# Where the small chain of statistics runs: from VectorE to ScalarE for all batches but the last

**Profiler page.** One profiled execution on the slowest core, in us unless ns is written; L12 is line 12 of the kernel. 1 busy time (PEld: TensorE's weight loads), 2 busy tenths in 40 slices (PEclk: granted clock), 3 DMA queues, 4 the chain that ended last, 5 costly groups with the idle time before them and its releaser, 6 DMA issues.

```text
span 1425.4 us, 47360 instructions
## 1 busy us (share of the span) xinstructions
PE 1317.9 (92%) x21610; PEld 1014.9 (71%) x21610; DVE 1142.8 (80%) x1435; ACT 471.9 (33%) x812; POOL 345.4 (24%) x156
## 2 busy tenths in 40 slices
PE   4989999999999999987458999999999999999997
PEld 3667776767677676766356778878777787877776
DVE  6898999999999999954115877877787787778787
ACT  0112454535353534441102333333333333333322
POOL 0000000000000000010013444444444444444443
PEclk9999999999999999998777999999999999999999
DMA  7889756656665656497978999999999999999997
GB/s 294 330 310 298 272 208 249 233 205 232 237 225 210 251 224 221 179 380 270 363 289 292 425 395 425 409 411 418 406 424 396 423 417 408 409 405 388 394 411 296
DMA packets 90202, 464.45 MB, mean 326 GB/s; under 512 B 24804, under 2 KB 32100, under 8 KB 38932
## 3 DMA queue, kind: packets, MB, share of 16 engines
q1 hardware_dynamic: 64804, 314.69, 58.2%
q10 hardware_dynamic: 25200, 146.75, 25.4%
HBM read 314.94 MB, written 146.28 MB: 324 GB/s over the span
## 4 chain that ended last, share of the span: by engine, by line
PE 53%; DVE 37%; DMA 5%; issue 3%; SPq 0%; POOL 0%; ACT 0%; DVEq 0%; POOLq 0%
PE ps_o L940 33%; DVE t L576 17%; DVE lh L583 16%; PE ps_o L957 10%; PE ps_h L927 4%; DMA lh<-weights 3%; DMA lh<-xt 2%; PE ps_f L907 1%; PE ps_gram L740 1%; DVE lh L570 1%; PE ps_aw L756 1%; PE ps_x L804 1%; PE ps_aw L764 0%; DMA xr<-x 0%; PE ps_x L793 0%
## 5 line engine op out<-in xcount | busy, mean ns | idle before, releaser
L673 DVE SCALAR_TENSOR_TENSOR ot<-ps_o,bias,hi 128x256 f32<-128x256 f32 (+1 forms) x768 | 380.9, 565 | 139.5 <-ACT hi L1101 139.5
L940 PE MATMUL ps_o<-lohi,wlh 128*128 128x256 f32 x2048 | 478.8, 386 | 5.6 <-issue 2.8
L940 PEld LDWEIGHTS ps_o<-lohi,wlh 128*128 128x128 f32 x2048 | 379.4, 190 | 88.6 <-issue 38.1
L469 POOL TENSOR_TENSOR lohi<-xr 128x1024 f32<-128x1024 f32 x128 | 304.1, 2376 | 451.5 <-DVE lohi L663 451.5
L1101 ACT ACTIVATE hi<-ps_o,bias 128x256 f32<-128x256 f32 (+1 forms) x384 | 181.8, 545 | 437.8 <-PE ps_o L957 437.8
L740 PEld LDWEIGHTS ps_gram<-lh 128*64 128x64 f32 x7552 | 235.2, 139 | 81.6 <-issue 50.6
L740 PE MATMUL ps_gram<-lh 128*64 128x65 f32 x7552 | 251.8, 224 | 37.4 <-DVE lh L583 32.6
L576 DVE TENSOR_TENSOR t<-lh 128x2048 f32<-128x2048 f32 x118 | 264.8, 2285 | 17.0 <-DMA lh<-xt 14.9
L583 DVE TENSOR_TENSOR lh<-t 128x2048 f32<-128x2048 f32 x118 | 265.4, 2291 | 6.1
L439 POOL TENSOR_TENSOR rstd<-var,table 128x1 f32<-128x1 f32 x16 | 35.0, 2190 | 594.8 <-DVE var L494 594.8
L663 DVE TENSOR_TENSOR lohi<-xr 128x1024 f32<-128x1024 f32 x128 | 155.5, 1215 | 10.2 <-DMA xr<-x 10.2
(11 more groups left out here) (93 smaller groups left out, 632.4 us busy)
## 6 DMA issues: line engine op xcount, KB each, us to landing
lh<-xt SPq DMA_DIRECT2D x128, 1024.0 KB, 6.9
xr<-x SPq DMA_DIRECT2D x128, 1024.0 KB, 9.9
out<-ot ACTq DMA_DIRECT2D x127, 1024.0 KB, 12.1
lh<-weights SPq DMA_DIRECT2D x16, 2048.0 KB, 19.0
a_scr<-wlh ACTq DMA_DIRECT2D x16, 256.0 KB, 6.5
lh<-a_scr SPq DMA_DIRECT2D x16, 256.0 KB, 6.7
f_scr<-fo ACTq DMA_DIRECT2D x15, 256.0 KB, 14.9
spec_scr<-spec SPq DMA_DIRECT2D x7, 512.0 KB, 5.2
```

Source lines behind the costliest of these rows:

```text
L469: pool.tensor_tensor(lohi[n % LOHI][:, 1, :, :], v[:, :, 0, :], v[:, :, 1, :], ALU.subtract).then_inc(hi_ready, 1)
L673: ins = dve.scalar_tensor_tensor(ot[n % OUT][:, r, j, :], ps_o[p % PAIRS][:, at, 0, :], bias3[:, 0, b:b + 1], hi[p % 2][:, at, :], ALU.add ...
L940: ins = pe.matmul(ps_o[p % PAIRS][:, 2 * bank:2 * bank + 2, s, :], wlh3[:, b, s, :], lohi[n % LOHI][:, s, 4 * h + 2 * bank:4 * h + 2 * ban ...
```

**Timings so far.**

| | before |
|---|---|
| median of 3 runs | 1424.18 us (1421.71 to 1425.61) |
| profiled execution | 1427.4 us, span 1425.4 us |
| TensorE busy | 1317.9 us, 92% of the span |
| VectorE busy | 1142.8 us, 80% |
| ScalarE busy | 471.9 us, 33% |
| GpSimd busy | 345.4 us, 24% |
| chain that ended last | VectorE 37% (L576 17%, L583 16%), TensorE 53% |

**Reference program.**

```python
def _gn(v, G=32, eps=1e-5):
    g = v.reshape(B_, G, C_ // G, H_, W_)
    m = jnp.mean(g, axis=(2, 3, 4), keepdims=True)
    s = jnp.var(g, axis=(2, 3, 4), keepdims=True)
    return ((g - m) / jnp.sqrt(s + eps)).reshape(v.shape)

x = x + _L0_conv_ref(_gn(x), w_LL, b_LL, w_LH, b_LH, w_HL, b_HL, w_HH, b_HH)
x = x + _L1_conv_ref(_gn(x), weights1, weights2)
```

**Modification.** ScalarE gets functions of its own for `variance`, the means that go into the mix (`mix_means`), `moments_x1`, `norm_x1` and `constant_terms`, at fixed steps of its own. VectorE keeps `gram_moments`, the two matrices `vt` and the products; for the last batch it makes everything as before. TensorE's `moments1` stands one step later, and `quadratic` has one more wait. The operations of VectorE that combined two arithmetic steps become one activation for each step; four terms that VectorE took in one instruction of four columns take four activations.

```diff
@@ -495,9 +502,10 @@
 
             def mix_matrices(b):
                 dve.wait_ge(pow0_done, b + 1)
-                step(dve.scalar_tensor_tensor(rm[:, b:b + 1], rstd0[:, b:b + 1], 2.0, gst[0][:, 0:1],
-                                              ALU.mult, ALU.mult))
-                dve.tensor_tensor(rmb[:, :], rm[:, b:b + 1], tab("mask"), ALU.mult)
+                if b == B - 1:
+                    step(dve.scalar_tensor_tensor(rm[:, b:b + 1], rstd0[:, b:b + 1], 2.0, gst[0][:, 0:1],
+                                                  ALU.mult, ALU.mult))
+                    dve.tensor_tensor(rmb[:, :], rm[:, b:b + 1], tab("mask"), ALU.mult).then_inc(rmb_ready, 1)
                 for s in range(2):
                     ins = dve.scalar_tensor_tensor(vt[:, s, :], mt4[:, s, :], rstd0[:, b:b + 1], tab("id2"),
                                                    ALU.mult, ALU.add)
@@ -505,7 +513,8 @@
 
             def products(b):
                 dve.wait_ge(u_done, b + 1)
-                dve.tensor_copy(mus[0:C, 0:5], ps_tiny[0:C, mu_cols:mu_cols + 5])
+                if b == B - 1:
+                    dve.tensor_copy(mus[0:C, 0:5], ps_tiny[0:C, mu_cols:mu_cols + 5])
                 dve.tensor_tensor(prod[:, :, :].rearrange("p s c -> p (s c)"), u,
                                   vt[:, :, :].rearrange("p s c -> p (s c)"), ALU.mult).then_inc(prod_ready, 1)
 
@@ -533,11 +542,8 @@
 
             def constant_terms(b):
                 dve.wait_ge(x1_norm, b + 1)
-                if b < B - 1:
-                    dve.wait_ge(x_read, rounds_before(b + 1))
-                else:
-                    dve.wait_ge(x_read, rounds_before(b) + ROUNDS // 2)
-                    dve.wait_ge(x_read_dve, ROUNDS // 2)
+                dve.wait_ge(x_read, rounds_before(b) + ROUNDS // 2)
+                dve.wait_ge(x_read_dve, ROUNDS // 2)
                 for i, (q, g) in enumerate(((0, 0), (QUADS - 1, 3))):
                     at = spec[b % 2][C * i:C * i + C, q, 0, g, 0:1]
                     ins = dve.tensor_tensor(at, at, dcv[C * i:C * i + C, i:i + 1], ALU.add)
@@ -596,30 +602,19 @@
                                               tab("sign")[:, 0:1], braw[:, 2 * s:2 * s + 1], ALU.mult, ALU.add))
             step(dve.tensor_scalar(mt[:, :, :], mt[:, :, :], 0.25, None, ALU.mult))
             step(dve.tensor_scalar(bconst[:, :], bconst[:, :], 0.5, None, ALU.mult))
-            dve.tensor_copy(bt[0:C, 1:4], braw[0:C, 1:4])
+            dve.tensor_copy(bt[0:C, 1:4], braw[0:C, 1:4]).then_inc(bias_ready, 1)
             dve.memset(gb[:, :, :], 0.0).then_inc(mats_ready, 1)
             for n in range(2, STEPS):
                 b, k = divmod(n, CHUNKS)
-                if b > 1 and k == 4:
-                    constant_terms(b - 2)
                 if b > 0 and k == 4:
                     gram_moments(b - 1)
-                if b > 0 and k == 6:
-                    variance(0, sums0, b - 1, sums0_done, var0_ready)
                 if b > 0 and k == 8:
                     mix_matrices(b - 1)
                 if b > 0 and k == 10:
                     products(b - 1)
-                if b > 0 and k == 12:
-                    moments_x1(b - 1)
-                if b > 0 and k == 14:
-                    variance(1, sums1, b - 1, sums1_done, var1_ready)
-                if b > 1 and k == 0:
-                    norm_x1(b - 2)
                 if n % 2 == 0:
                     butterfly(n // 2)
-            norm_x1(B - 2)
-            constant_terms(B - 2)
+            dve.wait_ge(x1_norm, B - 1)
             gram_moments(B - 1)
             for i in range(STAGES):
                 dve.wait_ge(a_stored[i], 16 * (CHUNKS // STAGES) * len(BY_MEMORY))
@@ -829,6 +824,7 @@
 
             def quadratic(b):
                 pe.wait_ge(vt_ready, b + 1)
+                pe.wait_ge(rmb_ready, b + 1)
                 pe.wait_ge(gram_copied, b + 1)
                 for s in range(2):
                     pe.matmul(ps_tiny[:, 8 + s * C:8 + (s + 1) * C], gb[:, s, 0:P], vt[:, s, :],
@@ -860,7 +856,7 @@
                     quadratic(b - 1)
                 if b > 0 and k == 9:
                     energies(b - 1)
-                if b > 0 and k == 11:
+                if b > 0 and k == 12:
                     moments1(b - 1)
                 gram(n)
                 if k == 13 and b in PLAIN:
@@ -1047,10 +1043,68 @@
                     ins = act.activation(gb[part, :, P + i:P + i + 1], g[part, :, C:C + 1], ACT.Copy)
                 ins.then_inc(gram_copied, 1)
 
+            links = [0]
+
+            def step(ins):
+                links[0] += 1
+                ins.then_inc(act_chain, 1)
+                act.wait_ge(act_chain, links[0])
+
+            def variance(i, sums_at, b, done, ready):
+                act.wait_ge(done, b + 1)
+                act.activation(gst[i][:, 0:1], sums_at[:, 0:1], ACT.Copy)
+                step(act.activation(sq_eps[:, :], sums_at[:, 1:2], ACT.Identity, bias=tab("eps")))
+                step(act.activation(sm[i][:, :], gst[i][:, 0:1], ACT.Copy, scale=gst[i][:, 0:1]))
+                act.activation(var[i][:, :], sm[i][:, :], ACT.Identity, scale=-1.0, bias=sq_eps[:, :])\
+                   .then_inc(ready, 1)
+
+            def mix_means(b):
+                step(act.activation(twice[:, :], gst[0][:, 0:1], ACT.Copy, scale=2.0))
+                act.wait_ge(pow0_done, b + 1)
+                step(act.activation(rmb[:, :], twice[:, :], ACT.Copy, scale=rstd0[:, b:b + 1]))
+                step(act.activation(rm[:, b:b + 1], rmb[:, :], ACT.Copy))
+                act.activation(rmb[:, :], rm[:, b:b + 1], ACT.Copy, scale=tab("mask")).then_inc(rmb_ready, 1)
+
+            def moments_x1(b):
+                mu = ps_tiny[0:C, mu_cols:mu_cols + 6]
+                act.wait_ge(bias_ready, 1)
+                act.wait_ge(e_done, b + 1)
+                act.activation(mus[0:C, :], mu, ACT.Copy)
+                step(act.activation(bt[0:C, 0:1], mu[:, 4:5], ACT.Identity, scale=-1.0, bias=braw[0:C, 0:1]))
+                act.activation(vec1[0:C, 0:1], bt[0:C, 0:1], ACT.Identity, scale=float(2 * HP * WP),
+                               bias=mus[0:C, 0:1])
+                for j in range(4):
+                    ins = act.activation(lin[0:C, j:j + 1], bt[0:C, j:j + 1], ACT.Identity, scale=float(HP * WP),
+                                         bias=mus[0:C, j:j + 1])
+                step(act.activation(sums[0:C, 0:1], mus[0:C, 5:6], ACT.Copy, scale=0.25))
+                for j in range(3):
+                    step(act.activation(sums[0:C, j + 1:j + 2], lin[0:C, j:j + 1], ACT.Identity,
+                                        scale=bt[0:C, j:j + 1], bias=sums[0:C, j:j + 1]))
+                act.activation(vec1[0:C, 1:2], lin[0:C, 3:4], ACT.Identity, scale=bt[0:C, 3:4],
+                               bias=sums[0:C, 3:4]).then_inc(vec1_ready, 1)
+
+            def norm_x1(b):
+                step(act.activation(red[0:C, :], gst[1][0:C, 0:1], ACT.Copy, scale=-float(SPAN * SPAN)))
+                act.activation(p0[C:P, :], braw[C:P, 1:2], ACT.Copy, scale=float(SPAN * SPAN // 2))
+                step(act.activation(p0[0:C, :], bt[0:C, 0:1], ACT.Identity, scale=float(SPAN * SPAN // 2),
+                                    bias=red[0:C, :]))
+                act.wait_ge(pow1_done, b + 1)
+                act.activation(dcv[0:C, 0:1], p0[0:C, :], ACT.Copy, scale=rstd1[0:C, :])
+                act.activation(dcv[C:P, 1:2], p0[C:P, :], ACT.Copy, scale=rstd1[C:P, :]).then_inc(x1_norm, 1)
+
+            def constant_terms(b):
+                act.wait_ge(x_read, rounds_before(b + 1))
+                for i, (q, g) in enumerate(((0, 0), (QUADS - 1, 3))):
+                    at = spec[b % 2][C * i:C * i + C, q, 0, g, 0:1]
+                    ins = act.activation(at, at, ACT.Identity, bias=dcv[C * i:C * i + C, i:i + 1])
+                ins.then_inc(spec_ready, 1)
+
             for n in range(STEPS):
                 b, k = divmod(n, CHUNKS)
                 if b > 0 and k == 0:
                     copy_gram(b - 1)
+                if b > 0 and k == 14:
+                    norm_x1(b - 1)
                 if b in PLAIN and k == 2 * PLAIN[b][-1] + 2:
                     copy_both(b)
                 by_memory = b - 1 in BY_MEMORY
@@ -1065,6 +1119,16 @@
                     take_round(b - 1, ROUNDS - 1)
                 if b > 0 and not by_memory and k < 12:
                     take_round(b - 1, 2 * k + 1)
+                if b > 0 and k == 3:
+                    variance(0, sums0, b - 1, sums0_done, var0_ready)
+                if b > 0 and k == 5:
+                    mix_means(b - 1)
+                if b > 0 and k == 10:
+                    moments_x1(b - 1)
+                if b > 0 and k == 12:
+                    variance(1, sums1, b - 1, sums1_done, var1_ready)
+                if b > 0 and k == 15:
+                    constant_terms(b - 1)
             copy_gram(B - 1)
```

(7 more changed lines are left out.)

**After the run.** The edit saved 0.77% of the run time.

| | before | after |
|---|---|---|
| median, first comparison | 1424.18 us (1420.21 to 1431.55) | 1411.4 us (1410.07 to 1418.54) |
| ratio after / before | | 0.9923, 95% interval 0.9894 to 0.9952 |
| profiled execution, and its span | 1427.4 us, span 1425.4 us | 1418.54 us, span 1416.6 us |
| TensorE busy | 1317.9 us | 1317.5 us |
| VectorE busy | 1142.8 us | 1125.6 us |

The change makes the kernel 12.8 us faster (0.8%). The profiled execution of the kernel after is the slowest of its five; a second profile of the same kernel, of an execution of 1411.49 us, comes with the experiments.

The account below looks back on a forecast made before the run. VectorE was taken to bound stage one, with TensorE close behind; 1.8 us won in each of six batches gives 11 us, plus perhaps 1 us in the batch ahead: 12 us less, 1412 us, range 1406 to 1421 us.

Parts of the forecast that it names:

- VectorE is the limit before: Stage one: VectorE sets the pace, busy 75.34 of a batch's 76.82 us, with the chain running through its butterflies.
- a link costs 0.12 us: Tiny statistics operations between VectorE's butterflies in stage one: each costs about 0.12 us, so 21 cost about 2.4 us a batch.
- VectorE's floor falls from 76.8 to 74.4 us: Stage one, per batch: taking 21 links off VectorE lowers its own floor by about 2.4 us.
- TensorE takes over with 1.4 to 2.3 us won: Stage one: TensorE, at 74.16 us a batch, sets the pace after 1.4 to 2.3 us a batch, expected 1.8 us.
- Six batches at this pace, 11 us: Stage one: six batches run at VectorE's pace, and 1.8 us won in each gives 11 us.
- Perhaps 1 us more in the batch ahead of them: Stage one: the batch before those six, slowed by its loads, gains perhaps 1 us more.
- the later stages only start earlier: Second and third stage: they only start earlier; no gain of their own was forecast.
- ScalarE hides 7 us more: Stage one: 31 small activations a batch, 5 us, or 7 us with waits, on top of ScalarE's 34.26 us, all hidden.
- The way to a slower kernel: Stage one: ScalarE stalls while TensorE wants a PSUM bank; 3 us lost in seven batches, 1445 us; slower overall: chance 0.07.

**Why the prediction was right, and where it was not.**

The prediction was 1412 us; 1411.4 us was measured. The main cause of the outcome is the one it named: VectorE set the pace of stage one, and 21 tiny operations ("links") a batch were taken off it. With as many tiny operations put back on VectorE and everything else of the change kept, VectorE went from 74.35 us a batch, its pace where nothing holds it, to 76.33 us, and the kernel from 1412.71 to 1419.78 us; with twice as many it took 80.43 us a batch and 1450.02 us. Before the change a batch had taken 76.83 us. That the total came out within 1 us is in part luck: the gain of stage one differed by 3.6 us between two executions of the same kernel.

- That VectorE is the limit before: right. With one of eight rows left out of the Gram matrix, which is 2.7 us less busy time for TensorE in each batch, a batch of the kernel before still took 76.88 us, against 76.75 us.
- That a link costs 0.12 us, and VectorE's floor falls from 76.8 to 74.4 us: right. With the same row left out of the kernel after, VectorE took 74.35 us a batch and waited for nothing. That is 2.48 us for 21 links, 0.118 us each. It is a mean: a link that waits for the one before it took 0.19 us, one that does not about 0.08 us.
- That TensorE takes over with 1.4 to 2.3 us won, likely 1.8 us: right in size on the mean, and only partly in kind. Taken from copy to copy of a batch's Gram matrix on ScalarE, two profiles of the same kernel won 1.5 us (75.22) and 2.5 us (74.26) a batch, 2.0 us on the mean; by the starts of VectorE's butterflies they won 1.7 and 2.2 us. TensorE's floor was taken too high: its busy column said 74.16 us, but two batches of the second profile, in which it never idled, took 73.4 and 73.5 us. So it lies under VectorE's new floor of 74.35 us, not over it. What brings TensorE level with VectorE are its waits at issue, in which it waits for nothing that the profile shows, 6.0 us over four batches in the first profile. They lay beside VectorE's work before, and now cost VectorE 4.5 us over six batches in the first profile and 1.7 us in the second, out of the 14.9 us by which its floor fell (6 x 2.48).
- Six batches at this pace, 11 us: from the second to the eighth copy of a Gram matrix the kernel before took 457.99 us, after it 449.78 and 446.16 us, so 8.2 and 11.8 us; by VectorE's butterflies 10.4 and 13.2 us.
- Perhaps 1 us more in the batch ahead of them: nothing shows. The second copy came at 162.72 us before, and at 164.62 and 162.86 us after. Between 0 and 163 us VectorE waited 14.9 us for loads before and 17.4 us in the first profile after. Over the kernels of this study that copy came between 159.3 and 166.8 us, so 1 us could not be seen there.
- That the later stages only start earlier: nearly. In the second profile the spans differ by 15.9 us, 4 more than those six batches give. From the copy of the last Gram matrix to the first matmul of stage two it took 35.36 us before and 32.76 us after, and from there to the first matmul of stage three's `inverse_h` 84.57 and 80.42 us; the rest of the kernel was 2.5 us longer. They look like differences between executions rather than the work of the change, as the kernel before with less Gram work took 30.46 and 79.52 us for the same two stretches; more was not tried.
- That ScalarE hides 7 us more: right. It was busy for 41.3 instead of 34.3 us a batch, the moments took 3.2 us of the step of some 5, and the only wait of TensorE for it, 0.80 us at the end of the stage, was there before the change too. The 7 us came out right by a wrong split: the sum was 31 activations at 0.16 us and some waits, where the activations themselves took 0.16 to 0.39 us and the waits hardly anything. The Trainium skill has it on the page "ScalarE: Activation LUTs", section "ACT is a hardware spline evaluator": 186 ns for a small activation with immediates, and about 93 ns more for each scale or bias that is read from memory. By that rule the trace agrees for operands in SBUF: 0.19 to 0.22 us with constants, 0.28 to 0.30 us with one such operand, 0.387 us with both. The 0.16 us of the copy that the sum was made from was a read of PSUM.
- The way to a slower kernel, with ScalarE standing in the chain while TensorE wants a bank: it did not occur.

VectorE's busy time fell by 17.2 us (1142.8 to 1125.6), the kernel's by 12.8 us. Seven batches gave up some 2.5 us each, but only six ran at VectorE's pace, and in some of those TensorE's own waits took over.

**What to carry to other kernels.**

When one engine streams large operations back to back, price the tiny ones between them by the gap that they open (with seven of them put back between two butterflies it was 1.10 us against 0.12 us with none), not by their busy time, and move them to an engine whose gaps are longer than the chain that is moved. Read the next limit from batches in which that engine never idles, not from its mean busy column, and then expect its own irregular waits to show, as they did here. Where two engines hand buffers to each other at nearly one pace, the chain that ended last can name either; each one's own starts and waits say how much it would gain. After a cut that changes an engine's number of instructions, compare stage by stage and with a twin that has the same cut: here both kernels with one Gram row left out of the first stage lost some 11 us in the third.

**What the runs showed of the hardware.**

GpSimd's power of one value in each partition took 2.57 us in 13 of 16 cases before, and 0.55 us when it began ahead of VectorE's next operation or while VectorE was idle. Before the change it began right behind the start of a butterfly operation in those 13; after it, anywhere in one, and took 0.55 to 2.7 us in the two profiles (start us, length us; first before, then after):

```profile
255.56 4.49 DVE L576 TENSOR_TENSOR t<-lh 128x2048 f32<-128x2048 f32 x2
255.69 2.57 POOL L439 TENSOR_TENSOR rstd<-var,table 128x1 f32<-128x1 f32 x1 [35.71 <-DVE var L494]
```

```profile
257.79 0.55 POOL L446 TENSOR_TENSOR rstd<-var,table 128x1 f32<-128x1 f32 x1 [29.90 <-ACT var L1058]
257.85 2.30 DVE L589 TENSOR_TENSOR lh<-t 128x2048 f32<-128x2048 f32 x1
```

In the first, the power ends 0.41 us after the first of the two butterfly operations (255.56 + 2.29 = 257.85, and 255.69 + 2.57 = 258.26), and in these three profiles it does so within 0.05 us in every other case in which it began inside one, however long before the end that was. The Trainium skill, page "SBUF — State Buffer", section "Who interferes with whom", says that a VectorE instruction with two inputs in SBUF and a GpSimd instruction that reads SBUF exclude each other for a whole instruction, and that the one that is issued first goes first. The trace agrees where VectorE's was first. Where the power was first, as in the second fence, VectorE's operation took 2.30 us, as it does anyway, so no wait of VectorE shows. It cost nothing here, as the power has more than a step of time.

TensorE's waits at issue were not expected to matter. They were 0.2 to 1.7 us each in the steady batches of stage one, in some batches none and in others up to three, all ending between 45 and 65 us behind ScalarE's latest copy of a Gram matrix. With fewer matmuls in stage one they summed to 16.1 us in stage three in place of 4.7 us.
